# First loads regrouped and reordered, and a new instruction order on every engine, in a two-block transformer kernel

### What is the reference?

```python
# x: 16 x 256 x 256, ctx: 16 x 77 x 256, fp32
x = x + L0_xattn(_layernorm(x), ctx)   # 16 heads of 64, one key and value head for all, causal mask
x = x + L0_ffn(_layernorm(x))          # 256 -> 1024 -> 256, exact gelu
x = x + L1_xattn(_layernorm(x), ctx)   # 16 heads of 16, bias that grows with the distance
x = x + L1_ffn(_layernorm(x))          # soft mixture of 16 experts with 16 slots each
return x

def L0_xattn(Q, K, W_q, W_k, W_v, W_o):
    q = (Q @ W_q).reshape(B, Sq, 16, 64).transpose(0, 2, 1, 3)
    k, v = K @ W_k, K @ W_v
    scores = einsum('bhqd,bkd->bhqk', q, k) / sqrt(64)
    attn = softmax(where(causal, scores, -1e9))
    out = einsum('bhqk,bkd->bhqd', attn, v)
    return out.transpose(0, 2, 1, 3).reshape(B, Sq, 1024) @ W_o
```

### What was edited?

It changes the first loads. The identity and both halves of the first sequence are one tile and one transfer, first on SyncE's queue. W_q is laid out by group of heads, so that each group is one stretch of 2 KB in every row; its first group is now the first transfer of ScalarE's queue, ahead of `early` and `small`, the second group and the last two follow on SyncE's queue, and the second sequence comes behind them.

It also changes the order of the instructions on all four engines, from the first step to the last. No computation is added or left out. The start of each engine's program:

```diff
-        sp.dma_start(st.x[:, 0, 0, :], d["x"][:, 0, 0:D]).then_inc(st.x_in[0], 16)
-        sp.dma_start(st.ident[:, :], d["ident"]).then_inc(st.ident_in, 16)
-        wq = d["wq"].rearrange("p (c n) -> p c n", c=DC)
-        sp.dma_start(att0.wq_raw[:, :, 0:2 * P], wq[:, :, 0:2 * P]).then_inc(st.wq0_in, 16)
-        sp.dma_start(st.x[:, 1, :, :], d["x"][:, 1, :].rearrange("p (q e) -> p q e", q=NC)).then_inc(st.x_in[1], 16)
-        sp.dma_start(att0.wq_raw[:, :, 2 * P:], wq[:, :, 2 * P:]).then_inc(st.wq1_in, 16)
+        sp.dma_start(st.first_tile[:, 0:P + NC * D], d["first"]).then_inc(st.x_in[0], 16)
+        wq = d["wq"].rearrange("p (g n) -> p g n", g=att0.GROUPS)
+        sp.dma_start(att0.wq_raw[:, 1, :], wq[:, 1, :]).then_inc(st.wq_in[1], 16)
+        sp.dma_start(att0.wq_raw[:, 2:, :], wq[:, 2:, :]).then_inc(st.wq_in[2], 16)
+        sp.dma_start(st.first_tile[:, P + NC * D:], d["x1"]).then_inc(st.x_in[1], 16)
         sp.dma_start(st.raw[:, DC * FF:], d["wo"]).then_inc(st.wo_in, 16)
...
         pro.warm(pe, 18)
+        att0.transpose_x(pe, 0)
         pro.keys0(pe)
-        att0.transpose_x(pe, 0)
         pro.values0(pe)
         att0.queries(pe, 0)
+        att0.queries(pe, 1)
+        att0.scores(pe, 0)
+        att0.queries(pe, 2)
         att0.transpose_x(pe, 1)
-        att0.scores(pe, 0)
-        att0.queries(pe, 1)
-        att0.queries(pe, 2)
+        att0.queries(pe, 3)
         att0.scores(pe, 1)
         pro.keys1(pe)
-        att0.queries(pe, 3)
...
-        act.dma_start(st.x[:, 0, 1, :], d["x"][:, 0, D:]).then_inc(st.x_in[0], 16)
+        act.dma_start(st.att0.wq_raw[:, 0, :], d["wq"].rearrange("p (g n) -> p g n", g=att0.GROUPS)[:, 0, :]).then_inc(st.wq_in[0], 16)
         act.dma_start(st.early_tile[:, :], d["early"]).then_inc(st.early_in, 16)
         act.dma_start(st.small_tile[:, :], d["small"]).then_inc(st.small_in, 16)
...
         att0.round_wq(act, 0)
-        pro.store_keys0(act)
         att0.round_x(act, 0, 0)
         att0.round_x(act, 0, 1)
+        pro.store_keys0(act)
         pro.store_values0(act)
         att0.round_wq(act, 1)
+        att0.store_queries(act, 0)
         att0.round_wq(act, 2)
-        att0.store_queries(act, 0)
         att0.round_wq(act, 3)
...
         ln.loaded_statistics(dve, 0)
+        att0.split_wq(dve, 0)
         ln.normalise(dve, 0, 0)
-        att0.split_wq(dve, 0)
-        ln.loaded_statistics(dve, 1)
         att0.split_x(dve, 0, 0)
         att0.split_x(dve, 0, 1)
         att0.masks(dve)
+        att0.split_wq(dve, 1)
+        ln.loaded_statistics(dve, 1)
+        att0.split_wq(dve, 2)
+        att0.split_wq(dve, 3)
         ln.normalise(dve, 0, 1)
-        att0.split_wq(dve, 1)
-        att0.split_wq(dve, 2)
```

More of the change, by code:

```diff
@@ L357, in queries @@
         for i in range(2):
-            at = (2 * g + i) * P
             for n, (k, (a, e)) in enumerate((k, ab) for k in range(DC) for ab in PASSES):
-                last = self.nc.tensor.matmul(self.q_bank[:, i * N:(i + 1) * N], self.wq[a][:, k, at:at + P], self.xT[b][e][:, k, :],
+                at = (2 * k + i) * P
+                last = self.nc.tensor.matmul(self.q_bank[:, i * N:(i + 1) * N], self.wq[a][:, g, at:at + P], self.xT[b][e][:, k, :],
                                              start=n == 0, stop=n == 2 * DC + 1)
@@ L1149, in _ @@
         att0.weigh_values(pe, 4)
+        att0.transpose_p(pe, 5, 0)
+        att0.scores(pe, 7)
+        att0.transpose_p(pe, 6, 0)
         att0.transpose_p(pe, 5, 1)
-        att0.scores(pe, 7)
-        att0.transpose_p(pe, 5, 0)
         att0.project(pe, 3)
@@ L1155, in _ @@
         att0.transpose_p(pe, 6, 1)
-        att0.transpose_p(pe, 6, 0)
         att0.project(pe, 4)
+        att0.project(pe, 5)
+        ffn.transpose_x(pe, 0)
         att0.weigh_values(pe, 6)
         att0.transpose_p(pe, 7, 0)
-        att0.project(pe, 5)
-        ffn.transpose_x(pe, 0)
         att0.transpose_p(pe, 7, 1)
+        ffn.up(pe, 0)
+        att0.weigh_values(pe, 7)
         att0.project(pe, 6)
-        att0.weigh_values(pe, 7)
-        ffn.up(pe, 0)
         ffn.up(pe, 1)
@@ L1181, in _ @@
         att1.queries(pe, 0)
-        ffn.down(pe, 5)
+        ffn.down(pe, 4)
         att1.scores(pe, 0)
         att1.scores(pe, 1)
+        ffn.down(pe, 5)
         ffn.down(pe, 6)
         ffn.down(pe, 7)
+        att1.scores(pe, 2)
         pro.values1(pe)
-        att1.scores(pe, 2)
+        att1.scores(pe, 3)
+        att1.transpose_p(pe, 0, 0)
         slots.add_up(pe)
+        att1.transpose_x(pe, 1)
         att1.transpose_p(pe, 0, 1)
-        att1.transpose_p(pe, 0, 0)
-        att1.transpose_x(pe, 1)
-        att1.scores(pe, 3)
+        att1.transpose_p(pe, 1, 0)
         att1.queries(pe, 1)
-        slots.spread_out(pe)
-        att1.transpose_p(pe, 1, 0)
-        att1.scores(pe, 4)
         att1.transpose_p(pe, 2, 0)
         att1.transpose_p(pe, 1, 1)
+        att1.scores(pe, 4)
         att1.transpose_p(pe, 3, 0)
+        slots.spread_out(pe)
         att1.transpose_p(pe, 2, 1)
@@ L1227, in _ @@
         first.transpose_dispatch(pe, 1)
+        second.transpose_x(pe)
         first.slot_inputs(pe, 0)
-        second.transpose_x(pe)
+        second.find_logits(pe)
         first.transpose_combine(pe)
         first.up(pe, 0)
-        second.find_logits(pe)
+        second.transpose_logits(pe)
+        first.transpose_hidden(pe, 0)
         first.slot_inputs(pe, 1)
-        first.transpose_hidden(pe, 0)
-        second.transpose_logits(pe)
-        first.up(pe, 1)
         pro.stay_warm(pe, 5)
         second.transpose_dispatch(pe, 0)
+        second.transpose_dispatch(pe, 1)
+        first.up(pe, 1)
+        second.slot_inputs(pe, 0)
+        second.transpose_combine(pe)
+        second.slot_inputs(pe, 1)
         first.transpose_hidden(pe, 1)
[L1240 to L1243, removed]
         second.up(pe, 0)
@@ L1246, in _ @@
         second.transpose_hidden(pe, 0)
+        first.down(pe, 0)
+        second.transpose_hidden(pe, 1)
         first.down(pe, 1)
-        second.transpose_hidden(pe, 1)
-        second.transpose_combine(pe)
         second.down(pe, 0)
@@ L1294, in _ @@
         att0.round_heads(act, 0)
+        slots.square(act)
+        att0.store_even(act, 1)
         ffn.round_weights(act, 0)
[L1296 to L1299, removed]
         att0.exponentials(act, 3, 0)
         att0.exponentials(act, 3, 1)
-        att0.store_even(act, 2)
[L1303 to L1307, removed]
+        att0.round_heads(act, 1)
+        pro.round_slopes(act)
+        att0.store_queries(act, 5)
+        ffn.round_weights(act, 1)
+        att0.exponentials(act, 4, 0)
+        att0.store_even(act, 2)
+        ffn.round_weights(act, 2)
         att0.exponentials(act, 4, 1)
@@ L1310, in _ @@
         att0.round_heads(act, 2)
+        ffn.round_weights(act, 3)
         att0.store_even(act, 3)
@@ L1394, in _ @@
         second.square(act, 1)
+        second.store_x(act)
         first.store_inputs_act(act)
-        second.store_x(act)
+        second.scale_even(act)
         first.store_hidden(act, 0)
-        second.scale_even(act)
+        second.exponentials(act, 0)
+        second.exponentials(act, 1)
         second.slot_exponentials(act, 0)
-        second.exponentials(act, 0)
-        first.store_hidden(act, 1)
-        second.exponentials(act, 1)
         second.slot_exponentials(act, 1)
         nc.scalar.activation(st.spare[:, 3:4], st.half[:, 0:1], ACT.Gelu)
+        first.store_hidden(act, 1)
         first.gelu(act, 0)
         second.store_inputs_act(act)
+        second.store_hidden(act, 0)
         first.gelu(act, 1)
-        second.store_hidden(act, 0)
         second.store_hidden(act, 1)
@@ L1426, in _ @@
         att0.masks(dve)
+        att0.split_wq(dve, 1)
+        ln.loaded_statistics(dve, 1)
+        att0.split_wq(dve, 2)
+        att0.split_wq(dve, 3)
         ln.normalise(dve, 0, 1)
-        att0.split_wq(dve, 1)
-        att0.split_wq(dve, 2)
-        att0.split_x(dve, 1, 0)
         att0.maxima(dve, 0, 0)
         att0.maxima(dve, 0, 1)
-        att0.split_wq(dve, 3)
         att0.sums(dve, 0, 0)
         att0.invert(dve, 0, 0)
+        att0.sums(dve, 0, 1)
+        att0.invert(dve, 0, 1)
+        att0.split_x(dve, 1, 0)
         att0.split_x(dve, 1, 1)
-        att0.sums(dve, 0, 1)
+        att0.maxima(dve, 1, 0)
+        att0.maxima(dve, 1, 1)
         att0.split_wo(dve, 0)
         att0.split_wo(dve, 1)
-        att0.maxima(dve, 1, 0)
+        att0.store_odd(dve, 0)
+        att0.sums(dve, 1, 0)
+        att0.sums(dve, 1, 1)
         att0.split_wo(dve, 2)
-        att0.invert(dve, 0, 1)
-        att0.maxima(dve, 1, 1)
+        att0.maxima(dve, 2, 0)
+        att0.invert(dve, 1, 0)
+        att0.invert(dve, 1, 1)
+        att0.maxima(dve, 2, 1)
         att0.split_wo(dve, 3)
-        att0.sums(dve, 1, 0)
-        att0.store_odd(dve, 0)
-        att0.invert(dve, 1, 0)
-        att0.sums(dve, 1, 1)
-        att0.invert(dve, 1, 1)
-        att0.maxima(dve, 2, 0)
```

(128 more changed lines are left out.)

102 lines of the change are left out of this document (47 added, 55 removed).

### Where does the old version spend its time?

The page is one execution under the profiler, slowest core; times in us unless marked ns, Lnnn a source line. Parts: engine busy times, 40 slices in busy tenths (PEclk is TensorE's granted clock), DMA queues, the critical chain, the costliest instruction groups (busy, mean ns, idle before and its releaser), DMA issues.

```text
span 154.6 us, 3363 instructions; the slowest of 8 cores (149.8 to 154.6 us)
## 1 busy us (share of the span) xinstructions
PE 141.9 (92%) x1243; PEld 119.5 (77%) x1243; DVE 98.3 (64%) x246; ACT 92.0 (60%) x266; POOL 43.7 (28%) x73
## 2 busy tenths in 40 slices
PE   7955989999999999799999999979999999899993
PEld 7835879888877877579999998766778778787761
DVE  0239158879887763851855515898878793837382
ACT  3033459797977649315741965758687982738500
POOL 1012010484094226400410200687324632320000
PEclk9996559999999999999999999999999999999999
DMA  3899991430009400000000000000000000000003
GB/s 61 185 334 353 320 328 50 125 153 2 0 0 358 189 0 0 2 4 0 0 4 0 0 2 4 0 0 2 0 4 0 4 0 0 0 4 2 4 0 136
DMA packets 3440, 10.17 MB, mean 66 GB/s; under 512 B 352, under 2 KB 1632, under 8 KB 2784
## 3 DMA queue, kind: packets, MB, share of 16 engines
q1 hardware_dynamic: 2992, 9.37, 18.4%
q10 hardware_dynamic: 432, 0.58, 1.5%
HBM read 9.43 MB, written 0.52 MB: 64 GB/s over the span
## 4 chain that ended last, share of the span: by engine, by line
PE 74%; ACT 7%; DVE 7%; DMA 6%; issue 4%; SPq 1%; DVEq 0%; ACTq 0%
PE all_pair L360 10%; PE all_pair L576 8%; PE all_pair L591 7%; PE all_pair L377 6%; PE all_pair L412 6%; DMA att_wq_raw<-in_wq 6%; PE all_pair L389 5%; PE all_pair L399 5%; PE all_pair L749 4%; PE all_pair L738 3%; PE all_pair L885 3%; PE all_pair L946 2%; PE all_pair L915 2%; PE all_pair L763 2%; PE all_pair L771 2%
## 5 line engine op out<-in xcount | busy, mean ns | idle before, releaser
L523 POOL TENSOR_TENSOR att_prob<-att_ex,att_rinv 128x308 f32<-128x308 f32 x16 | 12.9, 821 | 23.2 <-DVE att_rinv L488 23.2
L844 POOL TENSOR_TENSOR att_prob<-att_ex,att_rinv 128x308 f32<-128x308 f32 x16 | 11.1, 706 | 21.8 <-DVE att_rinv L823 21.8
L788 ACT ACTIVATE att_ex<-all_pair,att_mx 128x77 f32<-128x77 f32 x64 | 15.0, 348 | 3.7 <-DVE att_mx L813 3.7
L439 ACT ACTIVATE att_ex<-all_pair,att_mx 128x77 f32<-128x77 f32 x64 | 15.1, 335 | 3.4 <-DVE att_mx L478 3.1
L360 PE MATMUL all_pair<-att_xT_hi,att_wq_hi 128*128 128x256 f32 x32 | 10.9, 340 | 3.4 <-DVE att_xT_lo L473 2.7
L636 DVE TENSOR_TENSOR ffn_hT_lo<-all_pair,ffn_hT_hi 128x512 fp32r<-128x512 f32 x8 | 5.5, 687 | 9.2 <-ACT ffn_hT_hi L619 9.0
L613 ACT ACTIVATE all_pair<-all_pair,all_small 128x256 f32<-128x256 f32 x16 | 6.5, 446 | 7.3 <-PE all_pair L576 7.2
L389 PEld LDWEIGHTS all_pair<-all_ident,att_prob 128*77 128x77 f32 x64 | 7.0, 147 | 4.3 <-issue 3.2
L360 PEld LDWEIGHTS all_pair<-att_xT_hi,att_wq_hi 128*128 128x128 f32 x32 | 7.1, 222 | 4.0 <-issue 2.8
L101 DVE BATCH_NORM_STATS2 ln_stats<-all_x 128x6 f32<-128x256 f32 x16 | 6.1, 414 | 6.4 <-DMA all_x<-in_x 6.3
L360 PE MATMUL all_pair<-att_xT_lo,att_wq_hi 128*128 128x256 f32 x32 | 10.1, 315 | 0.0
(11 more groups left out here) (170 smaller groups left out, 408.9 us busy)
## 6 DMA issues: line engine op xcount, KB each, us to landing
all_raw<-in_ffn_w SPq DMA_DIRECT2D x2, 1024.0 KB, 9.7
all_raw<-in_expert_w SPq DMA_DIRECT2D x2, 1024.0 KB, 6.6
all_raw<-in_wo SPq DMA_DIRECT2D x1, 1024.0 KB, 11.4
att_wq_raw<-in_wq SPq DMA_DIRECT2D x1, 768.0 KB, 9.9
all_late<-in_late SPq DMA_DIRECT2D x1, 768.0 KB, 17.7
all_wkv<-in_wkv SPq DMA_DIRECT2D x1, 512.0 KB, 11.7
out<-moe_y SPq DMA_DIRECT2D x4, 128.0 KB, 1.7
all_early<-in_early ACTq DMA_DIRECT2D x1, 282.0 KB, 7.0
```

The lines of the kernel that those rows point to most:

```text
L439: last = self.nc.scalar.activation(self.ex[s % self.RING][:, h, r, :], self.s_bank[h][:, r * SK:(r + 1) * SK], ACT.Exp, bias=self.mx[s % 2 ...
L523: self.nc.gpsimd.tensor_tensor(self.prob[s % 2][:, h, :, :], self.ex[s % self.RING][:, h, :, :], self.rinv[s % self.RING][:, h, :].unsquee ...
L788: last = self.nc.scalar.activation(self.ex[m % self.RING][:, j, r, :], self.score_bank(m, j)[:, r * SK:(r + 1) * SK], ACT.Exp, bias=self.m ...
L844: self.nc.gpsimd.tensor_tensor(self.prob[m % self.RING][:, j, :, :], self.ex[m % self.RING][:, j, :, :], self.rinv[m % self.RING][:, j, :] ...
```

### How fast was the old version?

| | |
|---|---|
| time, two runs | 155.45 and 160.61 us, median 158.03 us |
| profiled execution: its own time | 156.53 us |
| its span, slowest core (core 5) | 154.6 us |
| spans of the 8 cores | 149.8 to 154.6 us |
| TensorE busy (matmul) | 141.9 us, 92% |
| VectorE busy | 98.3 us, 64% |
| ScalarE busy | 92.0 us, 60% |
| GpSimd busy | 43.7 us, 28% |
| chain that ended last | TensorE 74%, ScalarE 7%, VectorE 7%, DMA 6%, issue 4% |

### Faster or slower?

Faster: a run takes 2.2% less time than it did.

| | before | after |
|---|---|---|
| time, median of all runs | 157.56 us (10 runs) | 155.15 us (11 runs) |
| lowest run | 155.45 us | 152.68 us |
| ratio after / before | | 0.9775, 95% interval 0.9707 to 0.9843 |
| profiled execution: its own time | 156.53 us | 153.94 us |
| its span, slowest core | 154.6 us (core 5) | 152.0 us (core 4) |

The kernel became 2.25% faster, 3.5 us of 157; the interval shows a gain and leaves open whether it is more or less than 2%. The ratios leave out executions in which a whole die was slowed, among them the profiled one of the kernel with the later order undone (see the experiments), and the medians contain them.

The account below looks back on a forecast made before the run. Ahead of the first query loads and conversions bound the core, not TensorE, which then has almost no idle time to 57 us. 156.5 - 1.6 (start) - 1.9 (clock) = 153.0 us, between 149.5 and 156.8 us.

Parts of the forecast that it names:

- two terms that were set too high: Start of the kernel and clock: first query 1.6 us earlier, and 1.9 us for the clock.
- one that was set at nothing, The swaps in order add up to zero: Hundreds of other swaps in order: waits of tenths of a microsecond move both ways, zero with a wide margin.
- What bounds the start: a chain of loads and conversions, with W_q's first part last: Ahead of the first query matmul: loads and conversions bound, not TensorE; W_q's part lands 8.56 us after issue at 1.63 us.
- With W_q early, x leads, and the first tile of 320 KB lands 0.6 us later than the halves of 128 KB: First loads: with W_q's part first on ScalarE's queue x leads; 0.6 us allowed for the larger tile's later landing.
- The first query 1.6 us earlier: Start, slowest core: first query at about 11.6 us instead of 13.23 us, carried to the end.
- the 1.8 us from the normalised x to the query: Ahead of the first query: transposes, rounding and splits need about 1.8 us after x is normalised at 9.24 us.
- Clock: 1.9 us: Whole span: a shorter gap ahead of the queries spares part of some 3.5 us of clock loss, counted as 1.9 us.
- The gap behind the warm-up widens with the keys moved, and this costs clock: After the warm-up: keys behind the transposes widen the gap; clock term therefore 1.9 us; part of the 158.5 us slower case.

Follow-up runs that it names:

- the later order undone: The changed kernel with the instruction order of before on all four engines from the last three units of the first feed-forward on; ratio to before 0.9999.
- the slot product moved back: The changed kernel with TensorE's product that spreads the slot factors right behind the second query product again; ratio to before 0.9845, mean span 149.9 us.

### Why the sum came out right, though two of its terms were wrong

The gain has two causes, which the runs show to be of about the same size in the mean of the cores (3.8 us of 152.6), and neither alone shortens the slowest core much. The first is the new order of the instructions from the last units of the feed-forward on, above all in the second attention. It takes 1.2 us from that attention on a core at full clock (29.5 to 28.3 us), about 0.15 us from the end, and some 2.2 us from the attention on a core whose clock falls there. With only that order put back, all new loads kept, the slowest core took as long as before (ratio 1.000, interval 0.994 to 1.006); the mean span rose by 2.2 us and stayed 1.6 us below that of the kernel before. One line carries 1.0 us of the 1.2: the product that spreads the slot factors, now four groups of products later behind the second queries in TensorE's program. The second cause is the start of the kernel, that is the new loads with the new order up to the feed-forward. It brings earlier queries, 0.6 us at full clock up to the end of the feed-forward, and less time at half clock. With the later order alone, and loads and start as before, the ratio was 0.996 (interval 0.988 to 1.004) and the mean span 1.15 us below before; both parts together gave 0.9775.

The prediction was 153.0 us from 156.5 us, a gain of 2.2%; a median of 155.15 us, and a gain of 2.25% by the ratio, were measured. That the total fits is luck: two terms that were set too high stood against one that was set at nothing. Point by point:

- *What bounds the start: a chain of loads and conversions, with W_q's first part last.* True of the kernel before. On the slowest core that part landed at 10.2 us, x at 6.3 us.
- *With W_q early, x leads, and the first tile of 320 KB lands 0.6 us later than the halves of 128 KB.* Right in kind; this is the step that failed in size. x's statistics started 1.8 us later in the mean of the cores (4.75 to 6.57 us), and at 9.06 us on one of them. 320 KB of x and 256 KB of W_q were issued in the same instant on two queues. The Trainium skill, "DMA: Bandwidth & Descriptors", section "Issuing engines are not separate DMA queues", says that transfers started by different engines run on the same 16 DMA engines and interleave. The traces agree: with x in two transfers on two queues, both ahead of W_q, its statistics started at 4.4 us (how much of that is the splitting and how much W_q's later place was not separated), and then the context's tile, pushed to third place, landed last and the queries started at 12.90 us instead of 12.17.
- *The first query 1.6 us earlier.* Missed. It was 0.4 us in the mean of the profiled pair, and 0.8 us if all profiled executions are taken that have 18 products of ones and either the old or the new loads (12.55 and 12.73 us with the old loads, 12.17, 11.34 and 12.14 us with the new). Core 7 gained 1.4 us, but the slowest core of after starts its queries at 15.65 us, 2.4 us later than the slowest core of before: there the keys, now behind the transposes, and the values took 1.23 us each at half clock ahead of the queries, a term that the 1.8 us from the normalised x to the query left out. I had reckoned with the landing times of one core and one execution. On eight cores x lands between 4.6 and 9.1 us, and the slowest sets the time.
- *Clock: 1.9 us.* About right. Over the first attention and the feed-forward the mean excess above a core at full clock was 1.3 us before and 0.1 us after; in the second attention it was 0.7 and 0.4 us. That makes 1.5 us. Single executions scatter here (with the same loads and start, the excess up to the feed-forward's end was 1.0 us in the kernel with the later order undone and 0.3 us in that with the slot product moved back), but all executions that the ratio counts say nearly the same. Cores with a granted clock of at least 0.999 spanned 149.4 us in the mean before (11 of 128) and 147.3 us after (12 of 40), all cores 152.6 and 148.8 us: of the 3.8 us some 2.1 are there at full clock and some 1.7 go with the clock. The mechanism was tested: with 12 instead of 18 products of ones ahead of x the mean clock of all cores fell from 0.990 to 0.974 and their mean span rose by 1.6 us. With 24 products it was 0.993 and 0.5 us less, too little to be told from noise. The Trainium skill, "TensorE: Matmul & The Clock Gate", section "Part 1: The HAM clock gate", says that the throttled state is the default and activity releases it; the two runs with fewer and more products agree in sign, and the trace agrees at the start of the kernel, where the products of ones follow each other every 0.21 us for the first 4 to 7 us and every 0.11 us after that.
- *The gap behind the warm-up widens with the keys moved, and this costs clock.* It does widen: TensorE's idle time ahead of the first transposes rose from 0.97 to 1.74 us on core 7 and from 0.2 to 2.3 us in the mean of the cores. But the idle time directly ahead of the first query, 2.9 us in the mean before, is gone. The half clock then fell mostly on waiting and on small products, not on the queries and scores as before. On the slowest core the stretch from the first query to the feed-forward's end shrank from 85.1 to 81.5 us, which more than paid for its late start.
- *The swaps in order add up to zero.* Wrong, and this is the step behind the first of the two causes. At full clock the stretches got shorter by 0.6 us in the first attention and feed-forward, 1.2 us in the second attention and 0.15 us at the end, 2.0 us in all. The rows to read were in the trace before: in the second attention TensorE waited 0.32, 0.33 and 0.24 us for the slot factors and for stored probabilities. I took such waits as a wash because each is short. But a blocked TensorE also delays the scores behind it, and with them the exponentials and sums on which the next group depends. The 0.6 us of the first attention and feed-forward goes with the start: that stretch took 81.0 us at full clock with only the later order put back and 81.6 us with the later order alone. Its order and its loads were not separated.

So, by the profiled pair, 1.2 us too much for the start and 0.4 us too much for the clock stood against 2.0 us that I had set at zero.

What stays open: why neither part of the change alone shortens the slowest core as it shortens the mean of the cores, and whether the later order makes a fall of the clock in the second attention more or less likely. It fell there on 2 of 8 cores before, 2 of 8 after, 5 of 8 with the later order put back, 7 of 8 with the later order alone. These are single executions, and they don't sort by the order.

### What carries over to other kernels?

When a change reorders an in-order engine, look for each product that waits for a side computation and stands ahead of the main chain: a wait of 0.33 us there came with 1.0 us of delay, 0.6 us at the product and 0.4 us at the next scores, since the work that feeds the other engines stood behind it. When a load is brought forward, write down the landing times of all that the first product needs on all cores; the next one takes over at once. For a kernel whose time is that of the slowest of eight cores, compare stretches on cores at full clock and the mean span before reading a ratio, and ask for more than one execution before believing half a microsecond.

### What did the runs show of the hardware that was not expected?

- The same first load landed at very different times on the cores of one execution: 320 KB issued at 0.73 us was there at 4.6 us on core 3 and at 9.06 us on core 4.
- A short wait is no certain cause of a fall of the clock. Waits of about 1.0 us for the same tile led to half clock on some cores and not on others. With idle gaps of 3.2 to 3.4 us after the products of ones, cores 0 and 6 of the changed kernel kept a clock of 1.00; core 2, with only 2.35 us, fell to 0.57 in the stretch from 10 to 13 us, and core 4, with 4.3 us, to 0.51.
- The normalisation of two tiles of 128x256 took 0.74 us at the start of the kernel and 2.03 us in the second attention (core 7 before), on the same engine and with the same shapes. GpSimd was laying out the values of the second attention at that time; that this is the cause was not tested.
- The clock row of the page starts with the first clock record. Ahead of it, for 4 to 7 us, the row shows full clock while the products of ones ran at half the pace that they had later (0.21 against 0.11 us from one to the next).
